# Query products and row sums as strips of 32 columns behind the value sums of a block

### What is the reference?

```
B, N, D, H, DH, F = 16, 1024, 256, 16, 16, 1024
xn  = layernorm(x)                                # (B, N, D)
q   = einsum('bnhd,hed->bnhe', xn by heads, Wq)   # one 16x16 matrix a head
scores = einsum('bnhe,bmhe->bhnm', q, q) / DH**-0.5
s   = (softmax(scores) @ q) @ Wp.T + bp           # keys, queries and values are all q
y   = square(relu(xn @ W_fc.T)) @ W_proj.T
g   = silu(number of spikes of y in 5 steps / 5)
out = x + s * g
```

### What was edited?

The four query products and the row sums leave the side work. They are issued right behind a block's value sums and ahead of its first score tile, each as four strips of 32 columns, one behind the other in the instruction stream (a product is 12 matmuls of 128x32 weights and 512 columns, the row sums are 8 of 256 columns). The query products stand in slots 20, 23, 26 and 29 of a sequence, where they stood at the end of the side work of slots 20, 22, 23 and 25. The row sums were two groups, in slots 26 and 28; they become one in slot 33, and its result lies on 128 partitions with 256 columns, where it lay on 16 partitions with 1024. The transposes stay where they are. Cut to its core:

```diff
--- before.py
+++ after.py
@@ -95,17 +95,18 @@
 FC, Y, PROJ, XT, Q, C = "fc", "y", "proj", "xt", "q", "c"
-COUNT = {FC: KF * NH, Y: TT // 2, PROJ: TT // 2, XT: KD * NH, Q: KD * NH, C: NH}
-PREP = [(XT, k) for k in range(4)] + [(Q, k) for k in range(4)] + [(C, k) for k in range(2)]
+COUNT = {FC: KF * NH, Y: TT // 2, PROJ: TT // 2, XT: KD * NH, Q: KD * NH, C: 1}
+PREP = [(XT, k) for k in range(4)] + [(Q, k) for k in range(4)] + [(C, 0)]
 TAIL = [(PROJ, k) for k in range(2, 4)]
-BANK = {FC: [k % KF % 3 for k in range(16)], Y: [1, 2, 1, 2], PROJ: [2, 0, 2, 0], XT: [0, 0, 2, 0], Q: [0, 2, 2, 1], C: [1, 0]}
+BANK = {FC: [k % KF % 3 for k in range(16)], Y: [1, 2, 1, 2], PROJ: [2, 0, 2, 0], XT: [0, 0, 2, 0], Q: [0, 2, 1, 0], C: [0]}
 TERMS = ((0, 0), (0, 1), (1, 0))
 PIECES = {FC: 6, Y: 48, PROJ: 12}
 COLUMNS = {FC: 2, Y: 1, PROJ: 1}
-PLAIN = [(XT, 2, 0, 0), (XT, 3, 1, 0), (Q, 0, 1, -1), (Q, 1, 3, 0), (Q, 2, 3, -1), (Q, 3, 5, 0), (C, 0, 5, -1), (C, 1, 7, 0)]
+PLAIN = [(XT, 2, 0, 0), (XT, 3, 1, 0), (Q, 0, 1, -1), (Q, 1, 3, -1), (Q, 2, 5, -1), (Q, 3, 7, -1)]
+ROW_SUMS_AT = 24
...
@@ -160,7 +161,7 @@
 def plan(first, last, exact):
-    slots, ends = [[] for _ in TURNS], {}
+    slots, plain, ends = [[] for _ in TURNS], [[] for _ in TURNS], {}
     begins = stretches(first, last)
     for n, (pair, lengths) in enumerate(streams(first, last)):
         if not pair[0]:
...
@@ -198,17 +199,22 @@
         if n == 2:
             at = [[index for start, index in starts if 12 * half - 1e-6 <= start < 12 * half + 12 - 1e-6] for half in range(9)]
             whole = [(kind, k, at[half][which]) for kind, k, half, which in PLAIN]
+        if n == 3 and not exact:
+            whole = [(C, 0, min(index for start, index in starts if start >= ROW_SUMS_AT))]
         for kind, k, slot in whole:
-            if not (exact and kind == C):
+            if kind == XT:
                 slots[slot].append((1, kind, k, None, 0, True, True))
                 ends[(1, kind, k)] = slot + 0.98
+            else:
+                plain[slot].append((1, kind, k))
+                ends[(1, kind, k)] = slot + 0.3
     if exact:
         for pieces in slots:
             pieces.sort(key=lambda piece: piece[2] if piece[1] == Y else 0)
     ahead = [(0, FC, k) for k in range(AHEAD)] if first else []
     for group in ahead:
         ends[group] = -1.0 + 0.1 * group[2]
-    return ahead, slots, ends
+    return ahead, slots, plain, ends
 def placed(first, last, at):
...
@@ -453,9 +459,12 @@
                     for part, q in enumerate((q_hi, q_lo)):
                         for k in range(KD):
                             sp.dma_start(q_scratch[8 * k:8 * k + 8, part, :, :], q[:, k, :]).then_inc(s.q_out, 16)
-                    sp.wait_ge(s.c_set, b * 2 + 2)
-                    sp.dma_start(c_scratch, c_row[:, :]).then_inc(s.c_out, 16)
                     wait_apart(sp, s.q_out, b * 64 + 64)
+
+                def store_c(b):
+                    wait_apart(sp, s.c_set, b + 1)
+                    for strip in range(G):
+                        sp.dma_start(c_scratch[:, strip * D:strip * D + D], c_row[STRIP * strip:STRIP * strip + H, :]).then_inc(s.c_out, 16)
                 def load_stack(b, g, odds=(0, 1)):
                     wait_apart(sp, s.scored, (b - 1) * 128 + (NG + g + 1) * 16)
...
@@ -471,7 +480,9 @@
                             sp.dma_start(dst, src).then_inc(s.stack_in[g], 16)
                     if exact:
                         return
-                    wait_apart(sp, s.c_out, b * 16 + 16)
+                    if g == 0:
+                        store_c(b)
+                    wait_apart(sp, s.c_out, b * 64 + 64)
                     for odd, base in enumerate(BASES):
                         sp.dma_start(query_stack[base + 32:base + 33, at, :],
                                      c_scratch.rearrange("(a i w) n -> w a i n", a=1, w=2)[odd, :, at, :]).then_inc(s.stack_in[g], 16)
...
@@ -643,11 +654,25 @@
                             ins = nc.tensor.matmul(bank[:, :], w_q[:, chunk, :], xn_t[parity][:, chunk, cols], start=True, stop=True)
                         else:
                             ins = product(bank[:, :], lambda x: w_q16[:, x, chunk, :], lambda x: xn_t16[parity][:, x, chunk, cols])
+                    ins.then_inc(s.pe_done[kind], 1)
+
+                def strip_group(b, parity, kind, k, bank):
+
+                    if kind == Q:
+                        chunk, half = k % 2, k // 2
+                        pe.wait_ge(s.xnt_set, b * 4 + (k + 1))
+                        for n, (x, y) in enumerate(TERMS):
+                            for strip in range(G):
+                                own = slice(STRIP * strip, STRIP * strip + STRIP)
+                                ins = nc.tensor.matmul(bank[own, :], w_q16[:, x, chunk, own],
+                                                       xn_t16[parity][:, y, chunk, half * HALF:(half + 1) * HALF],
+                                                       start=n == 0, stop=n == 2)
                     else:
-                        pe.wait_ge(s.sq_set, b * 4 + (2 * k + 2))
+                        pe.wait_ge(s.sq_set, b * 4 + 4)
                         for chunk in range(KD):
-                            ins = nc.tensor.matmul(bank[0:H, :], head_sum[:, chunk, :], q_sq[:, chunk, k * HALF:(k + 1) * HALF],
-                                                   start=chunk == 0, stop=chunk == KD - 1)
+                            for strip in range(G):
+                                ins = nc.tensor.matmul(bank[STRIP * strip:STRIP * strip + STRIP, 0:D], head_sum[:, chunk, :],
+                                                       q_sq[:, chunk, D * strip:D * strip + D], start=chunk == 0, stop=chunk == KD - 1)
                     ins.then_inc(s.pe_done[kind], 1)
                 def sums(b, at, upto):
...
@@ -779,11 +804,14 @@
                         whole_group(b, parity, group[1], group[2], bank)
                     if first and not exact:
                         pe.wait_ge(wp_split, 3)
-                    for (at, length), pieces in zip(TURNS, slots):
+                    for (at, length), pieces, plains in zip(TURNS, slots, plain):
                         if at >= LAG:
                             sums(b, at - LAG, at - LAG + length)
                         elif not first:
                             sums(b - 1, 2 * STEPS + at - LAG, 2 * STEPS + at - LAG + length)
+                        for group in plains:
+                            bank = bank_free(group)
+                            (whole_group if exact else strip_group)(b + 1, 1 - parity, group[1], group[2], bank)
                         score_tile(b, at)
                         score_tile(b, at + 1)
                         early = len(pieces) if length == 3 else len(pieces) * 3 // 5
...
@@ -922,16 +952,15 @@
                                                    ALU.mult, ALU.subtract).then_inc(s.qlo_set, 1)
                 def c_rows(b, k, bank):
-                    dve.wait_ge(s.pe_done[C], b * 2 + (k + 1))
-                    wait(dve, s.c_out, b * 16)
+                    dve.wait_ge(s.pe_done[C], b + 1)
+                    wait(dve, s.c_out, b * 64)
                     wait(dve, s.min_set, b * 2)
-                    nc.vector.tensor_scalar(c_row[:, k * HALF:(k + 1) * HALF], bank[0:H, :], -1.0 / CROW,
-                                            -SHIFT * QS * QS / CROW, ALU.mult, ALU.add).then_inc(s.c_set, 1)
-                    if k == NH - 1:
-                        dve.wait_ge(s.c_set, b * 2 + 2)
-                        nc.vector.tensor_reduce(c_min[:, 1:2], c_row[:, :], AX.X, ALU.min).then_inc(s.min_set, 1)
-                        dve.wait_ge(s.min_set, b * 2 + 1)
-                        nc.vector.tensor_tensor(c_min[:, 0:1], c_min[:, 0:1], c_min[:, 1:2], ALU.min).then_inc(s.min_set, 1)
+                    nc.vector.tensor_scalar(c_row[:, :], bank[:, 0:D], -1.0 / CROW, -SHIFT * QS * QS / CROW, ALU.mult, ALU.add) \
+                        .then_inc(s.c_set, 1)
+                    dve.wait_ge(s.c_set, b + 1)
+                    nc.vector.tensor_reduce(c_min[:, 1:2], c_row[:, :], AX.X, ALU.min).then_inc(s.min_set, 1)
+                    dve.wait_ge(s.min_set, b * 2 + 1)
+                    nc.vector.tensor_tensor(c_min[:, 0:1], c_min[:, 0:1], c_min[:, 1:2], ALU.min).then_inc(s.min_set, 1)
                 def x_split(b, parity, k, bank):
```

More of the change, by code:

```diff
@@ L296, in build @@
         ident = const[:, 0:P]
-        head_sum = sb("head_sum", [P, KD, H], BF16)
+        head_sum = sb("head_sum", [P, KD, STRIP], BF16)
         minus_half = sb("minus_half", [P, TT], FP32)
@@ L311, in build @@
         key_row = [key_stack[base + 32:base + 33, :, :].bitcast(INT32) for base in BASES]
-        c_row = sb("c_row", [H, N], FP16)
+        c_row = sb("c_row", [P, D], FP16)
         q_store = sb("q_store", [P, TT, D], FP32)
@@ L339, in build @@
         s_b = sb("s_b", [P, HALF], FP32)
-        c_min = sb("c_min", [H, 2], FP32)
```

(19 more changed lines are left out.)

### What does the profiler show before the change?

The page is one execution under the profiler, slowest core; times in us unless marked ns, Lnnn a source line. Parts: engine busy times, 40 slices in busy tenths (PEclk is TensorE's granted clock), DMA queues, the critical chain, the costliest instruction groups (busy, mean ns, idle before and its releaser), DMA issues.

```text
span 2478.1 us, 67896 instructions
## 1 busy us (share of the span) xinstructions
PE 2409.4 (97%) x25556; PEld 1007.1 (41%) x25556; DVE 1525.2 (62%) x2579; ACT 1998.7 (81%) x2123; POOL 728.3 (29%) x681
## 2 busy tenths in 40 slices
PE   6999999999999999999999999999999999999996
PEld 2434344443444434344343444434444343443343
DVE  7356665566555676565666655665566765656664
ACT  3878888888888888888888888888888888888785
POOL 5123322233322233222333222333222332223420
PEclk8999999999999999999999999999999999999999
DMA  5021120201203011030211202112020110302100
GB/s 144 11 61 45 37 86 19 75 32 53 69 19 88 33 46 61 27 96 19 58 48 39 84 19 74 32 56 68 18 88 35 46 61 26 97 19 59 65 19 27
DMA packets 61645, 127.60 MB, mean 51 GB/s; under 512 B 15889, under 2 KB 17170, under 8 KB 58898
## 3 DMA queue, kind: packets, MB, share of 16 engines
q1 hardware_dynamic: 61042, 122.86, 15.9%
q10 hardware_dynamic: 288, 0.39, 0.1%
HBM read 89.11 MB, written 34.08 MB: 50 GB/s over the span
## 4 chain that ended last, share of the span: by engine, by line
PE 94%; DVE 2%; ACT 2%; issue 1%; DMA 0%; ACTq 0%; SPq 0%; POOL 0%; DVEq 0%; POOLq 0%
PE acc L668 39%; PE scores L695 22%; PE aux L581 14%; PE aux L572 13%; PE aux L587 2%; PE aux L563 2%; ACT e L868 2%; PE aux L637 2%; PE aux L649 1%; DMA q_scratch<-q_lo 0%; DVE cnt L996 0%; DMA const<-consts 0%; DVE h_t L984 0%; DVE acc_t L1030 0%; DVE r L978 0%
## 5 line engine op out<-in xcount | busy, mean ns | idle before, releaser
L868 ACT ACTIVATE e<-scores 128x1024 f32<-128x1024 f32 x2048 | 1956.7, 1025 | 427.5 <-PE scores L695 424.7
L668 PE MATMUL acc<-e,v_ones 128*32 128x512 f32 (+1 forms) x10240 | 1015.5, 514 | 7.3 <-issue 4.1
L695 PE MATMUL scores<-query_stack,key_stack 49*128 49x512 f16 x4096 | 693.0, 382 | 20.4 <-ACT e L868 16.1
L1244 POOL TENSOR_TENSOR r_squared<-r 128x512 f32<-128x512 f32 x256 | 268.6, 1049 | 902.3 <-DVE r L978 883.8
L668 PEld LDWEIGHTS acc<-e,v_ones 128*32 128x32 f32 x10240 | 267.5, 109 | 476.8 <-issue 356.7
L572 PE MATMUL aux<-xn_t,w_fc 64*128 64x512 f16 x3024 | 452.2, 377 | 2.7 <-DVE y_sb L959 1.8
L581 PE MATMUL aux<-w_proj,h_t 64*128 64x256 f16 x6144 | 436.0, 269 | 0.0
L695 PEld LDWEIGHTS scores<-query_stack,key_stack 49*128 49x128 f16 x4096 | 157.9, 94 | 593.6 <-ACT e L868 513.4
L581 PEld LDWEIGHTS aux<-w_proj,h_t 64*128 64x128 f16 x6144 | 333.3, 94 | 98.9
L1247 POOL TENSOR_TENSOR h_t<-r_squared,h_t 128x512 f16<-128x512 f32 x256 | 308.9, 1207 | 37.3 <-POOL r_squared L1244 1.7
L1009 DVE STREAM_TRANSPOSE acc_t<-acc 128x512 f32<-128x512 f32 x128 | 91.4, 714 | 309.4 <-PE acc L668 307.2
(11 more groups left out here) (74 smaller groups left out, 1064.6 us busy)
## 6 DMA issues: line engine op xcount, KB each, us to landing
key_stack<-q_scratch SPq DMA_DIRECT2D x381, 64.0 KB
query_stack<-q_scratch SPq DMA_DIRECT2D x381, 64.0 KB
x_tok<-x SPq DMA_DIRECT2D x16, 1024.0 KB, 4.9
x_out<-x SPq DMA_DIRECT2D x32, 512.0 KB, 3.8
out<-x_out SPq DMA_DIRECT2D x31, 512.0 KB, 2.7
q_scratch<-q_hi SPq DMA_DIRECT2D x32, 256.0 KB
q_scratch<-q_lo SPq DMA_DIRECT2D x32, 256.0 KB
query_stack<-c_scratch SPq DMA_DIRECT2D x128, 4.0 KB
```

The costliest lines, as they stand in the source:

```text
L668: ins = nc.tensor.matmul(acc[STRIP * n:STRIP * (n + 1), cols], v_ones[:, j, G * g + n, :], e[:, tile, n % 2, cols], start=j == 0 and low = ...
L695: return nc.tensor.matmul(bank, key_stack[base:base + 49, at, j * P:(j + 1) * P], query_stack[base:base + 49, at, half * HALF:(half + 1) * ...
L868: nc.scalar.activation(e[:, tile % NE, :, :], scores[tile % 2][:, :, :], ACT.Exp, scale=4.0 if exact else SCORE_SCALE).then_inc(s.exp_done, 1)
L1244: nc.gpsimd.tensor_tensor(r_squared[:, :], tile, tile, ALU.mult).then_inc(s.rsq_set, 1)
```

### What were the times without the change?

| | before |
|---|---|
| median of three runs | 2477.91 us |
| span of the profiled execution | 2478.1 us |
| times of the three executions | 2477.91, 2478.8, 2477.59 us |
| TensorE matmul busy | 2409.4 us, 97% |
| ScalarE busy | 1998.7 us, 81% |
| VectorE busy | 1525.2 us, 62% |
| GpSimd busy | 728.3 us, 29% |
| mean granted TensorE clock | 0.993 |
| chain that ended last, by engine | PE 94%, DVE 2%, ACT 2%, issue 1% |

### What was predicted before the run?

TensorE, busy for 97% of the span, sets the end, with ScalarE a close second inside each block. Net +0.9 us times 15 prepared sequences gives +13 us, less about 1 us at the first: 2490 us, range 2476 to 2503.

### Did it help?

Slower: a run takes 0.73% more time than it did.

| | before | after |
|---|---|---|
| median | 2477.8 us | 2496.4 us |
| range of the runs | 2477.59 to 2478.8 us | 2495.29 to 2498.95 us |
| ratio, 95% interval | | 1.0073 (1.006 to 1.0085) |
| span of the profiled execution | 2478.1 us | 2493.5 us |
| that execution's own time | | 2495.29 us |

The kernel is 0.7% slower, although TensorE is busy for less time. From the page after: busy time and instructions by engine, and the chain that ended last.

A forecast was written before the change was run, and what follows sets the result against it.

The forecast's parts named there:

- The main cause: In thinned blocks, losing a product gains at most 0.43 us; behind the value sums its 0.65 us is paid in full.
- +0.9 us a sequence: Per sequence: 2.8 us added for products and row sums, less 1.7 us for four products and about 0.2 for row sums.
- That a product pays 0.1 us on each side for changing the array's shape: At query products in the side work: some 0.1 us on each side; strips behind the value sums avoid extra shape changes.
- The rival, that the waits for ScalarE would not grow: In thinned blocks: 0.2 us per product and about 1 us of row sums saved per sequence, about 2450 us; faster 0.13.
- The row sums: Per sequence: 0.2 us added; first group, in a four-tile block already waiting 0.47 us, gains 0; second about 0.2 us.
- The step that failed is the start: Before the first sequence: its shorter preparation returns about 1 us, once.

### Why was the prediction right, and where it was not?

The forecast was 2490 us, slower by 12 us; the kernel took 2496.4 us against 2477.8 us, slower by 18.6 us, inside the range of 2476 to 2503.

**The main cause was as predicted: the query products were moved out of time in which TensorE would have waited for ScalarE anyway, into time that nothing hides.** Only two buffers hold score tiles, so a block's third tile cannot be written sooner than about 1.51 us after its first, when the exponential has read that one. A product in between had cost 0.86 us, but taking it away brings the third tile only 0.43 us closer (1.94 to 1.51 us). Behind the value sums the product costs its full 0.65 us, and ScalarE idles for it (1.05 us ahead of such a block, 0.41 us ahead of one without). Four of each make 2.6 - 1.7 = +0.9 us a sequence, as the forecast had it; the trace shows 0.87. Three experiments carry this. With exponentials over half the columns, so that the waits go, the same change turned from 18.6 us slower to 13.1 us faster (2428.14 to 2415.06 us), and a block without its product became 0.86 us shorter. With the products as strips but left in the side work (beside the new row sums) the kernel took 2482.3 us, and inside a sequence it was 0.11 us shorter than before: the strips cost nothing that can be seen, their place does. With whole products at the new place a sequence took 0.42 us more than with strips, so the form does save 0.1 us a product, as forecast.

**That a product pays 0.1 us on each side for changing the array's shape** held: a whole 128x128 product starts 1.43 us behind the value sums, strips 1.32 us, and the product that cost 0.86 us in the side work costs 0.65 us as strips behind the value sums, which is 0.1 us less for either side. The Trainium skill, "TensorEngine Tiling (Array Packing)", section Key Properties, says that changing the tiling mode drains TensorE. The traces agree: the cost appears between value sums, which are strips themselves, and a whole product, and is absent between value sums and strips.

**The rival, that the waits for ScalarE would not grow**, with 2450 us, fell: they grew from 16.1 to 35.4 us, from 38 waits to 112.

**The row sums were a little mis-sized.** The group in the four-tile block was put at a gain of 0, as that block already waits for ScalarE; it gave 0.15 us, because it lay behind the third tile, where that wait is, and ahead of the fourth, which now comes 0.92 us behind the third instead of 1.07. With 0.21 us for the other and 0.22 us of cost, the row sums give 0.14 us a sequence where they were forecast to come out even; so a sequence costs 0.72 us and not 0.9.

**The step that failed is the start**: "the shorter preparation of the first sequence returns about 1 us". It costs 1.7 us. TensorE is done with it 1.6 us sooner, but 1.3 us of that is an earlier start of its first matmul (15.12 us instead of 16.39 us), for which no cause is shown, so the work itself got only 0.3 us shorter. And the first score tile now waits 3.96 us for the transfer of the row sums (44.05 us instead of 42.31 us). Their store into DRAM was put behind the stack's first loads and in four pieces, and is issued at 37.16 us instead of 30.23 us; the prediction priced TensorE's part alone. No run moved the store back, so what it alone costs is read from the trace.

**What was left out altogether is the return of TensorE's loop.** In the kernel after, TensorE has gaps there that add 3.2 us over six returns, in which it waits for nothing that the profile shows. They are the smaller case of a thing the prediction had no term for: with the row sums alone changed, the kernel took 2514.5 us, 37 us more than before, while its work inside a sequence was 0.14 us shorter; adding 144 waits that are always met to the loop took it to 2476.64 us. In size this lies above the whole effect under study, and it could have hidden it or turned it round.

The 18.6 us are therefore: about 11 us of unhidden products and row sums (15 sequences, 0.72 us each), 1.7 us of start, 3.2 us of gaps at the loop's return, -0.4 us in the first sequence and at the end together, and some 3 us that the profiled executions do not assign: their spans differ by 15.4 us only. The span before holds a stretch of about 3.6 us where the loop ends (a gap of 2.73 us and slower work behind it), which most executions of that kernel, by their spans of 2475 to 2476 us, do not seem to have.

So the mechanism was right and gives some 11 of the 18.6 us. That the total stayed inside the range is partly luck: about 8 us come from the start, the loop's return and what is not assigned, where the forecast had -1 us for the start and nothing else. With whole products at the new place, a kernel that does only 0.42 us more in a sequence, the gaps at the return put the time at 2530.9 us, far outside it.

### What carries over to other kernels?

Before moving work to save a change of the array's shape, ask what else runs while it stands where it is: if a second engine needs that time through a double buffer, removing it saves only down to that engine's latency (0.43 of 0.86 us here), and at a place where that engine is idle the work is paid in full. Compare variants by distances between the same instructions inside the loop as well as by total time: two programs with the same work differed by 38 us, and the trace has that difference in gaps at the loop's return. A cheap way to see such a gap is the row with a wait that names only "issue" at the first instruction of the loop; a cheap test is to add waits that are always met, most of them in blocks where the engine waits anyway (144 of them here, with no cost inside a sequence).

### What did the runs show of the hardware?

- TensorE's gap at the return of a long loop is not set by the loop's work. Counted in the built program, a matmul as two instructions, a loop of 5,506 (the kernel before) had gaps of 0.2 to 0.3 us at its returns. Both kernels with 5,518 (the one in which only the row sums were moved, and the one with whole products behind the value sums) had gaps of 3.3 to 6.2 us, one of 1.6 us excepted, with a slower clock behind them. In those with 5,662 (the kernel after, the one with the strips in the side work, the one with the waits added) the gap at the return was 0.2 to 0.3 us again and the block behind it at most 0.9 us longer, two returns with 3.9 and 2.8 us excepted; in the kernel after with short exponentials it was up to 1.55 us longer. That the length is what matters is not shown: only one kernel was lengthened, and no run moved the code without lengthening it.
- The traces point to the fetching of instructions. In the kernel in which only the row sums were moved (three profiles) and with whole products behind the value sums, TensorE stops for over 3 us at 23 of 24 returns, and each time it goes on 1.6 to 1.8 us after a 16 KB packet of one of the two queues that carry instructions has landed, whether the packet lands 1.6 or 4.5 us into the stop (in the stop of 5.74 us it lands at 499.09 us, and TensorE starts at 500.79 us). With the waits added, such packets land 3.7 to 3.9 us before and 3.2 to 4.2 us after the return, and TensorE goes on at once. No run sets this apart by itself.
- Around a stop of 5.74 us TensorE was granted 1.2 GHz instead of 2.4 for about 3 to 7 us: 16 matmuls of the value sums took 2.79 us instead of 1.50, which makes the gap dearer by 1.3 us.
- Twelve matmuls of 128x32 weights over 512 columns took 0.76 us up to the scores, as three of 128x128 do (0.75 us): four strips read the same columns side by side at no loss that can be seen.
